# A gated scan with routed experts: the block stage written out, its last block in a new order

## The diff under test

All steps of the block stage are written out, so that s is a number in each of them. In a middle step two of the four shared down products come behind the transposes of `h2`; ACT and DVE take `h2T` and `x_c` earlier. Step 14 ends with all of Newton, step 15 begins with the normalisation. In step 15 the gate products have the banks `zv`, the last up product has `tr`, the low parts of `innerT` are made by DVE, and the shared down products of block 14 come behind the router. Block 15's shared down products run in two halves (`last_shared_down`). `wd` is split one piece each in steps 6, 9 and 12 and one behind the tables, `w` partly behind the tables too. SP reads its first registers ahead of the waits for the sends.

```diff
-        def half_steps(eng, half):
-            for s in range(-1, 4):
-                half(s, s % 4, s // 4)
-            with eng.Fori(1, B // 4 - 1) as i:
-                for m in range(4):
-                    half(4 * i + m, m, i)
-            for s in range(B - 4, B + 1):
+        def half_steps(half):
+            for s in range(-1, B + 1):
                 half(s, s % 4, s // 4)
...
+            def last_shared_down(k):
+
+                pe.wait_ge(shared_added, 2 * k)
+                for c in range(KC):
+                    pe.wait_ge(innerT_ready, 2 * k + c + 1)
+                    for j in range(J):
+                        dst = shared_out[j // 2][:, (j % 2) * D:(j % 2 + 1) * D]
+                        for a, b in PASSES:
+                            end = pe.matmul(dst, innerT[a][:, c, j * P:(j + 1) * P], wshd[b][:, c, :],
+                                            start=j % 2 == 0 and a == b == c == 0,
+                                            stop=j % 2 == 1 and c == KC - 1 and a == 1)
+                        if c == KC - 1:
+                            end.then_inc(dn_done, 1)
+
...
-                if tail:
-                    for j in range(J):
-                        shared_down_of(k - 1, j)
+                if tail and front:
+                    shared_down_of(k - 1, 0)
+                    shared_down_of(k - 1, 1)
                 if back:
                     back_transposes(0)
                     back_transposes(1)
+                if tail and front:
+                    shared_down_of(k - 1, 2)
+                    shared_down_of(k - 1, 3)
+                if last:
+                    last_shared_down(k - 1)
...
+                if last_back:
+                    for j in range(J):
+                        shared_down_of(k - 1, j)
                 if back:
                     shared_gate(0)
...
+                if last_back:
+                    act.wait_ge(newton, NEWTON * (s + 3))
+                    for j in range(J):
+                        h2(j)
+                    h2T_out(0)
+                    h2T_out(1)
+                    inner_hi(k - 1, 0)
+                    inner_hi(k - 1, 1)
...
+                    expert_hi(0, 4)
+                    under_out()
+                    silu_out(0)
+                    inner_hi(k, 0)
+                    silu_out(1)
+                    inner_hi(k, 1)
+                    down_hi(E // 4 - 1)
+                    expert_hi(4, E // 2)
+                    return
...
                 xn_of(0)
-                xn_of(1)
                 if front:
                     c_out(0)
+                xn_of(1)
                 xn_of(2)
+                if back:
+                    h2T_out(0)
+                    h2T_out(1)
                 xn_of(3)
                 if front:
                     gates_out(1)
...
+                if last_back:
+                    gated_inner(k - 1, 1)
+                    all_places(k - 1, mt)
+                    h2T_rest(0)
+                    h2T_rest(1)
+                    odds_reciprocal(k - 1)
+                    odds_of(k - 1)
+                    odds_total(k - 1)
+                    best_weight(k - 1, mt)
+                    inner_lo(k - 1, 0)
+                    inner_lo(k - 1, 1)
+                    logits_out()
...
+                    choose()
+                    add_shared(0)
+                    add_shared(1)
+                    expert_lo(0)
+                    expert_lo(1)
+                    gated_inner(k, 0)
+                    all_places(k, m)
+                    inner_lo(k, 0)
+                    odds_reciprocal(k)
+                    expert_lo(2)
+                    gated_inner(k, 1)
+                    return
...
+                if s in DOWN_SPLIT:
+                    down_lo(DOWN_SPLIT.index(s))
                 next_newton(0)
                 next_newton(1)
...
-            dve.wait_ge(w_hi_ready, E // 2)
-            dve.tensor_tensor(w_lo[:, E - 2:E, :], raw_w[:, E - 2:E, :], w_hi[:, E - 2:E, :].bitcast(F32),
-                              ALU.subtract).then_inc(w_lo_ready, 1)
+            dve.wait_ge(wd_hi_ready, E // 4)
+            dve.tensor_tensor(wd_lo[:, E - 4:E, :], raw_down[:, E - 4:E, :], wd_hi[:, E - 4:E, :].bitcast(F32),
+                              ALU.subtract).then_inc(wd_lo_ready, 1)
+            for e in range(4, E // 2):
+                dve.wait_ge(w_hi_ready, e + 1)
+                dve.tensor_tensor(w_lo[:, 2 * e:2 * e + 2, :], raw_w[:, 2 * e:2 * e + 2, :],
+                                  w_hi[:, 2 * e:2 * e + 2, :].bitcast(F32), ALU.subtract).then_inc(w_lo_ready, 1)
```

More of the change, by code:

```diff
@@ L339, in _ @@
             wait_apart(sp, bias_ready, 3)
[L340 to L343, removed]
+            for b in range(4, B):
+                load_x(b, b % 4, b // 4)
+                load_expert(b - 4)
             for e in range(B - 4, B):
@@ L773, in half @@
                     gates_out(1)
[L774 to L781 removed]
                     c_out(1)
[L783 removed]
+                if s in DOWN_SPLIT:
+                    down_hi(DOWN_SPLIT.index(s))
                 if back:
@@ L790, in half @@
                         turned_out(xT[0], tr[g], g, xT_hi)
-                if back:
-                    act.wait_ge(below_ready, 2 * k + 2)
-                    if known(k, 1):
-                        act.wait_ge(probs_ready, k)
-                    act.activation(under[:], below[:], ACT.Tanh, scale=0.5).then_inc(under_ready, 1)
+                if back and not xn_next:
+                    silu_out(1)
+                    under_out()
+                elif back:
+                    under_out()
                     inner_hi(k, 0)
                     silu_out(1)
-                expert_hi(2)
             act.wait_ge(attn_w_in, W * 9)
@@ new lines, in inner_lo, with logits_out @@
+                def inner_lo(b, c):
+                    dve.wait_ge(innerT_hi, 2 * b + c + 1)
+                    dve.tensor_tensor(innerT[1][:, c, :], act_s[:, c, :], innerT[0][:, c, :].bitcast(F32),
+                                      ALU.subtract).then_inc(innerT_ready, 1)
+                def logits_out():
+                    dve.wait_ge(router_done, k + 1)
+                    both = misc[:, 0:J * 2 * E].rearrange("q (j a e) -> q j e a", a=2, e=E)
+                    dve.tensor_reduce(logits[:], both, AX_X, ALU.add).then_inc(logits_ready, 1)
+                    wait_apart(dve, logits_ready, k + 1)
+                    for j in range(J):
+                        dve.max(best[:, j, :], logits[:, j, :]).then_inc(best_ready, 1)
@@ new lines, in half @@
+                if last:
+                    odds_of(k - 1)
+                    steps_to_table(s, 0, 1)
+                    odds_total(k - 1)
+                    steps_to_table(s, 1, 3)
+                    best_weight(k - 1, mt)
+                    inner_lo(k - 1, 1)
+                    steps_to_table(s, 3, 18)
+                    add_shared(0)
+                    steps_to_table(s, 18, 20)
+                    add_shared(1)
+                    steps_to_table(s, 20, 22)
+                    expert_lo(3)
+                    return
@@ L1099, in half @@
                 means(3)
-                if tail and not last:
+                if tail:
                     places(k - 1)
@@ L1106, in half @@
                     y_gated(0)
-                if tail and not last:
+                if tail:
                     slots(k - 1, mt)
-                if last_back:
-                    expert_lo(2)
-                if tail:
                     add_shared(0)
+                if back:
+                    h2T_rest(0)
                 if front:
@@ L1140, in half @@
                 if front:
                     y_sum(1)
+                if not xn_next:
+                    y_stats(2)
+                    y_stats(3)
+                    best_index(0)
+                    best_index(1)
+                    y_means(2)
+                    y_means(3)
+                    dve.wait_ge(h2_ready, J * k + J)
+                    dve.wait_ge(ln2_moments, J * f + J)
+                    between = (lambda: best_index(2), lambda: best_index(3), below_best, below_second, choose)
+                    for i in range(NEWTON):
+                        next_newton(i)
+                        if i < len(between):
+                            between[i]()
+                    gated_inner(k, 0)
+                    return
```

280 lines of the change are left out of this document (136 added, 144 removed).

## What the kernel has to compute

```python
x = x + attn(layernorm(x))      # a gated linear scan over the rows of a block
x = x + ffn(layernorm(x))
# attn: a = tanh(x WA'), b = x WB', g = sigmoid(x Wg' + bg), dx = x WD' + bD
#       h_t = a_t h_(t-1) + b_t;  y = (h WC') g + dx (1 - g)
# ffn:  shared = (silu(x Wsg) * (x Wsu)) Wsd
#       p = softmax(x Wr); the two best of 16 experts per row, weighted by p
#       routed = sum over them of p_e * ((silu(x Wg_e) * (x Wu_e)) Wd_e)
```

## Baseline

| | us |
|---|---|
| timed runs, median of 3 (lowest, highest) | 727.12 (725.27, 727.82) |
| profiled execution | 720.55 |
| its span, first to last instruction | 718.7 |
| PE busy (share of the span) | 623.5 (87%) |
| DVE busy | 522.4 (73%) |
| POOL busy | 422.1 (59%) |
| ACT busy | 319.7 (44%) |
| mean granted clock of PE | 0.937 |

### One profiled run, no edit

The page is one execution under the profiler, slowest core; times in us unless marked ns, Lnnn a source line. Parts: engine busy times, 40 slices in busy tenths (PEclk is TensorE's granted clock), DMA queues, the critical chain, the costliest instruction groups (busy, mean ns, idle before and its releaser), DMA issues.

```text
span 718.7 us, 16924 instructions
## 1 busy us (share of the span) xinstructions
PE 623.5 (87%) x4404; PEld 570.3 (79%) x4405; DVE 522.4 (73%) x1570; ACT 319.7 (44%) x647; POOL 422.1 (59%) x529
## 2 busy tenths in 40 slices
PE   2679999999999899999987664999999969999992
PEld 1668889889887898889876654988898868888892
DVE  8757788878876888888788782766677646766672
ACT  4454455535553555446654521434343323433340
POOL 3211765576656656766567542566766746767765
PEclk9878999989989999999999676999999989999997
DMA  8901422342134223650122217378777558778770
GB/s 255 318 29 52 141 78 86 119 141 100 72 111 141 68 95 118 216 213 34 67 82 90 89 41 273 123 234 253 234 235 238 178 147 252 226 230 256 236 218 14
DMA packets 77916, 109.69 MB, mean 153 GB/s; under 512 B 11495, under 2 KB 54813, under 8 KB 77862
## 3 DMA queue, kind: packets, MB, share of 16 engines
q1 hardware_dynamic: 61990, 66.84, 30.9%
q0 software_dynamic: 15872, 42.24, 15.8%
HBM read 58.37 MB, written 54.85 MB: 158 GB/s over the span
## 4 chain that ended last, share of the span: by engine, by line
PE 44%; issue 16%; POOL 13%; DVE 12%; ACT 9%; DMA 3%; SPq 1%; POOLq 1%; DVEq 0%; ACTq 0%
PE zv L415 15%; PE dn L415 7%; PE tr L409 6%; POOL best_rows L1400 5%; POOL second_rows L1394 5%; PE gu L415 4%; ACT ring L673 3%; PE misc L555 3%; POOL x_c L1385 2%; ACT xn L673 2%; PE cb L415 2%; PE zv L457 2%; PE misc L415 2%; DVE states L1075 2%; PE cb L409 1%
## 5 line engine op out<-in xcount | busy, mean ns | idle before, releaser
L415 PE MATMUL zv<-w_hi,bx 128*128 x640 | 125.9, 299 | 0.0
L457 PE MATMUL zv<-wgd,xT 128*128 128x256 f32 x768 | 113.3, 302 | 0.0
L1464 POOL DMA_INDIRECT sums<-y,target x80 | 78.9, 986 | 51.6 <-DVE y L1280 24.9
L1464 POOL DMA_INDIRECT out<-y,target x80 | 78.9, 986 | 44.9 <-issue 22.0
L457 PEld LDWEIGHTS zv<-wgd,xT 128*128 128x128 f32 x768 | 103.6, 195 | 1.9
L415 PEld LDWEIGHTS zv<-w_hi,bx 128*128 128x128 f32 x640 | 95.8, 194 | 4.6
L409 PE MATMUL tr<-ident,ring 128*128 128x128 f32 x448 | 67.3, 280 | 23.7 <-issue 13.0
L1400 POOL DMA_INDIRECT best_rows<-ring,slot x64 | 72.4, 1131 | 18.8 <-issue 17.3
L1394 POOL DMA_INDIRECT second_rows<-ring x64 | 69.9, 1093 | 21.2 <-issue 16.3
L1264 DVE TENSOR_TENSOR bx<-tr,bx 128x512 fp32r<-128x512 f32 x80 | 55.3, 692 | 37.1 <-ACT bx L837 25.8
L837 ACT ACTIVATE bx<-tr 128x512 fp32r<-128x512 f32 x79 | 47.3, 599 | 76.4 <-PE tr L409 76.3
(11 more groups left out here) (197 smaller groups left out, 1457.4 us busy)
## 6 DMA issues: line engine op xcount, KB each, us to landing
ring<-best_rows SPq DMA_DIRECT2D x80, 258.0 KB
ring<-second_rows SPq DMA_DIRECT2D x80, 130.0 KB
ring<-sums SPq DMA_DIRECT2D x80, 128.0 KB, 2.4
xs<-in_x SPq DMA_DIRECT2D x16, 512.0 KB, 3.8
best_rows<-fill_rows SPq DMA_DIRECT2D x2, 2064.0 KB, 15.9
second_rows<-fill_rows SPq DMA_DIRECT2D x2, 1040.0 KB, 10.8
raw_w<-in_gate_w SPq DMA_DIRECT2D x16, 128.0 KB
raw_w<-in_up_w SPq DMA_DIRECT2D x16, 128.0 KB
```

Source lines behind the costliest of these rows:

```text
L415: last = pe.matmul(dst, lhs(a, c), rhs(b, c), start=m == 0, stop=m == len(steps) - 1)
L457: end = pe.matmul(two[:, h], xT[a][:, c, rows], wgd[b][:, c, at:at + D], start=False, stop=at == 0 and h == 1 and (a, b, c) == (1, 0, KC - 1))
L1464: pool.indirect_dma_start(out=rows, out_offset=bass.IndirectOffsetOnAxis(ap=target[:, r, h:h + 1], axis=0), in_=y[:, r, h, :], in_offset=N ...
```

## Measured

Run time went down by 4.0%.

The changed kernel takes 697.25 us (median of 4 runs, 694.49 to 698.15), the kernel before 726.19 beside it (4 runs): a ratio of 0.9601, 95% interval 0.958 to 0.9621, 28.9 us less. The forecast was 705.5, between 694 and 718. The profiled execution of the changed kernel took 697.29, its span is 695.5.

A forecast was written before the change was run, and what follows sets the result against it. Bound: the `odds` ring at 22.9 us per step, TensorE's waits and clock falls, then the last stretch's chain. Savings 11.8 + 1.6 + 8.1 = 21.5 from the 727.1 median gave 705.6, stated as 705.5, range 694 to 718.

The forecast's parts named there:

- steps 1 to 13: Middle steps of the block stage, 306.0 us before: forecast 294.2, so 11.8 saved.
- the last stretch: From the end of step 14's TensorE work to the first expert product: 8.1 us saved, bounds 4 and 11.
- the ring: Chain without TensorE from one `odds` to the next, through VectorE, ScalarE and GpSimd's sends: 22.9 us, forecast 22.4.
- the ring loses one `xn`: In a middle step, ScalarE's `x_c` moves ahead of the second `xn`, shortening the chain between `odds` by 0.5 us.
- Two or three falls: TensorE clock falls left in the thirteen middle steps, of five before; about 6.2 us gained, net 4.
- The step splits: Weight splits `wd_lo`, pairs in steps 13 and 14 made singles in steps 6, 9 and 12: 0.6 us saved.
- VectorE idles about 0.9 before the reciprocal: In every late step VectorE waits for `odds`, so a single split leaves only 0.2 to 0.3 us each.
- the splits that now run beside the sends take back 0.35 each on some: Between the addition and the first expert product: with 0.7 us less for table registers, 16.4 becomes 16.2.
- The rule that was weighed against the change: VectorE two-input SBUF instructions and GpSimd SBUF reads exclude each other; three holds of 1.18 would take 3.5 us back.
- TensorE's pace: Rival, chance 0.13: with the clock up, all thirteen middle steps take 21.6 us; 692 in all.
- The sends are held: Rival, chance 0.08: three step sends and four last-block best sends each held a whole split of 1.18 us; 713.
- The alternation: Rival, chance 0.17: the clock still drops in half of the middle steps, mean 23.5 us; 717 in all.

## Looking back

### Why the prediction was right, and where its steps failed

By its own sum, against the profiled execution that it started from: steps 1 to 13 saved 14.6 (11.8 forecast), step 0 with what stands ahead of it 1.5 (1.6), the last stretch 6.4 (8.1), and the expert stage 0.7 (nothing). That is 23.2 of span against 21.5. The other 5.7 of the measured 28.9 belong to no step of the sum: the profiled execution of before lay that far below the median beside which the change was timed, since it had fewer falls of the clock than most. The changed kernel's profiled execution lies at its median, as it has no falls in steps 1 to 13. A difference subtracted from the median was therefore too small; the rows at clock below 1 in the earlier trace rows were the place to ask how many there are in other executions. That the measured time lies 8.2 under the forecast and no further is in part luck: too little was forecast for the steps and too much for the last stretch, and the ring's 0.5 was right in size alone.

**The ring.** 22.4 was forecast, 22.37 came, for the wrong reason. The step "the ring loses one `xn`" failed: taken back, it cost 0.09. What went, by the rows, is a hold of GpSimd's first send (1.53 against 1.07, 0.46 of the 0.53). In the kernel before, VectorE's sum and that send start together behind GpSimd's addition:

```profile
287.12 0.69 DVE L967 SCALAR_TENSOR_TENSOR ring<-gate_t,x_c 128x512 f32<-128x512 f32 x1 [0.34 <-issue]
...
287.22 1.53 POOL L1394 DMA_INDIRECT second_rows<-ring  x1 [0.19 <-issue]
```

In the changed kernel `h2T`'s low part stands ahead of that sum, and the send starts 0.15 before it (139.47 against 139.62) and takes 1.07. The sum reads two tiles in SBUF. Either edit alone moves the two apart (1.07 without the early `x_c`; without the transposes' move 1.16 to 1.17 in seven of steps 2 to 12 and 1.38 to 1.47 in four; odds 22.46 and 22.48 apart), so that the second of them adds almost nothing. "Nothing else in the ring is touched" had left out two links: the sum beside the send, and the row numbers, on which the send hangs once `x_c` is early.

**The clock.** Two or three falls were left in the sum, a net 4; there were none. The step was right in its mechanism (the wait moves away from the router, to the second gate products, where 0.21 to 0.35 is named) and too careful in its size. The experiment without the transposes' move gives the price: 6.1 us in the steps. That a wait as such lets the clock fall is not what the runs show: behind each step split TensorE waits 1.34 to 1.39 at the start of the next step, and the clock stays at 1.00. A router wait of 0.5 to 0.7 was followed by a fall in some steps and not in others, and step 10 of the kernel before kept its clock with 1.15. What decides it stays open.

**The step splits.** 0.6 was put down for all; a split lengthens its step by 1.2 to 1.35, the next one gives back 0.44, so three cost about 2.5. The sends beside a `wd_lo` take 1.37 in these steps, 0.41 more than by themselves, close to the 0.35 of the prediction. The step that failed is "VectorE idles about 0.9 before the reciprocal": the split does not stand there but ahead of `xT`'s low parts, for which the next step's first product waits 1.34.

**The last stretch.** Up to the addition it went better than the sum had it (10.4 earlier against 7.9). Router to last `up` product is 14.2, as forecast (14.3); 0.6 of the difference lies ahead of the router, and 1.8 lies between the last `up` product and the addition, 6.2 against 8.0. Of this 1.0 is a hold the other way round, which the sum had left out: in the kernel before, VectorE's `per_expert` takes 1.17 at 421.88, beside GpSimd's `innerT` (421.75 for 1.26), and 0.18 now that VectorE makes `innerT` itself. Then the step "the splits that now run beside the sends take back 0.35 each on some" failed: one send was held for 4.97 by five splits in a row. The rule that was weighed against the change, and given at most 3.5 us in the middle steps, decided here, where it was taken as cover. The Trainium skill (SBUF — State Buffer, Who interferes with whom) lets whichever engine issues first keep the shared ports for the whole of one instruction. These traces agree for single operations (1.53 and 1.37). Beside the train the `best_rows` send did not get its turn between two instructions either (5.93, 10.47, and 2.52 with gaps), yet the `second_rows` sends did (2.00 and 1.90), and so did the `best_rows` send at 366.20 of the earlier trace rows: it ends at 367.54, while two `wd_lo` run without a gap from 365.49 to 367.85. What decides whether it does stays open. The same section counts among the contenders operations with one input in a mode that uses both port pairs; the run with `tensor_scalar` of 0.62 us agrees.

**The loop.** Nothing was given for it, and nothing came. The Trainium skill (Runtime: NRT & Kernel Launch, Instruction fetch mechanics) has a taken branch break the sequential prefetch; the 2.09 us of the earlier trace rows went when the loop was written out, and the time did not move. Whether that gap was such a fetch, no run shows.

**The rivals.** "TensorE's pace" (692) did not come with this change, but with the odds moved as well. "The sends are held" (713) named the right mechanism and, with the last block's best sends, the place; the count was wrong, as one of the four lost 4.97 and not each of them 1.18. The alternation is gone.

### What to carry to other kernels

Do not count the time in which GpSimd sends rows as cover for a run of VectorE operations from SBUF to SBUF: such a run can hold a send to its end. Put it behind the sends, or leave gaps in it. When a loop runs through several engines, look in each engine's order for a link whose input is ready early but which stands behind long work: moving `odds` one send forward gave 11.7 us, and no engine did less. And before an estimate starts from one profiled execution, place that execution among the timed ones by its clock.

### What the runs showed of the hardware

An indirect send of GpSimd that takes 0.96 by itself, and that starts beside a VectorE operation from SBUF to SBUF already running, ends 0.83 to 0.94 behind the end of that operation (1.37 beside `wd_lo`, 1.53 beside the sum). One place was held longer: the third `best_rows` send of the last block ended 0.84 behind the last of a train in three kernels, whatever the length of the train (2.5, 4.6 and 9.2 us of `w_lo`), and 0.18 more between its operations let the send through. A train without a gap does not hold every send: two `second_rows` sends beside the same train were let in behind one operation (2.00 and 1.90). No run tells the two cases apart.

Operations that read one input from PSUM did not hold a send: the one at 140.85 in the changed kernel takes 0.96 beside `h2T`'s low part, which had started 0.03 earlier. A send that starts shortly ahead of a single operation from SBUF to SBUF is hardly held (1.07 at 139.47, 0.15 ahead of the sum).
